# The crop's matmuls write PSUM in row order, and ScalarE delivers each unit in nine runs of 48

## The chip, the cores and the metric

The kernel runs on the 8 cores of one Trainium2 chip. Each core takes one image of the batch and runs the same program; they exchange nothing. The metric is device microseconds of the slowest core.

## The reference

For each image (128 x 128 positions, 256 channels) two layers are computed, each added to its input. The first is group normalisation and an attention over channels. The second is group normalisation again and a gate, one number per channel, that comes from the covariance of a crop of 48 x 48 positions. The part that matters here is how that covariance is formed:

```python
# layer 1, input x normalised by groups
x_sub = x[:, oh:oh + ch, ow:ow + cw, :]           # 48 x 48 positions, 256 channels
M = ch * cw                                       # 2304
xs = x_sub.reshape(b, c, M)                       # a reshape, not a transpose
I_hat = Minv * (jnp.eye(M, dtype=x.dtype) - Minv * jnp.ones((M, M), dtype=x.dtype))
cov = jnp.einsum('bcm,mn,bdn->bcd', xs, I_hat, xs)
...                                               # Newton steps for the root, two small convolutions
return y * x                                      # y: 256 gates in (0, 1)
```

The reshape takes the crop in its own order (row, column, channel) and cuts it into 256 rows of 2304. Since 2304 = 9 x 256, row c of `xs` is made of nine positions in sequence, 9c to 9c + 8 in the order (row, column), with all 256 channels of each. So the covariance is a sum of nine Gram products, one for each position j within its nine.

## The kernel before

The image is kept in SBUF throughout (`xs`). It is loaded with the image's rows on the partitions; at the end of the load it is transposed, so that channels are on the partitions. `part(k, a)` is that form: head (a = 0) or remainder (a = 1) in float16 of channel block k, addressed by column w and row h, with rows side by side and columns 512 elements apart.

The program has these stages: load with Gram product and channel sums (0 to about 80 us), attention weights, the crop, its Gram product, three Newton steps, four matrix vector products, the two convolutions, and the last pass, in which every pair of columns is multiplied by the final weights and stored. Between dependent steps TensorE runs steps from a table (`CHAIN`): transposes (R, T) and early products (E). In the crop's stage there are three E steps, written `fill("crop")`.

The crop is handled in 6 units of 9 rows (the last has 3) and 2 blocks of 128 output channels, so 12 products (`CROPMM`), ten of 9 x 48 = 432 columns and two of 3 x 48 = 144. For each product i:

- TensorE (`crop_product`, L897 to L907): six matmuls (two channel blocks, and head x head, remainder x head, head x remainder) add up in one bank of PSUM out of three (`CB`). The moving operand is read as 48 columns of the image with 9 neighbouring rows each, and the result is written in the same order, one element after the other. It waits until the bank's last evacuation is done (`g32_done`).
- ScalarE (L399): evacuates the bank with scale and bias into `g32`, in row order. Then (through `copy`, L329) it rounds that to float16, the heads, in `ghl`, where the nine positions j are apart and c runs contiguously. From product 3 on, the evacuation waits until VectorE has read the buffer of `g32` (`gl_done`, `gs_done`).
- VectorE: adds the nine values of each c into `gsum` (L623), waits for the heads (`gh_done`), and writes the remainders (L625), value less head, beside them.

When all twelve are through, TensorE sums the channels into a row (L820 into `ROW`, waits for `gs_done`) and forms the Gram product from `ghl` (L933, L934, waits for `gl_done`). All later stages hang on these. Product 0 stands ahead of the row product (L820 into `ROW`) from which VectorE works out the bias `nb1`, so the first evacuation can't start before that.

The shapes that the profile prints are element counts, without steps: "128x432" says nothing of how the 432 lie.

Of the kernel before, what the change touches and what calls it, by code (L numbers as in the profile page):

```python
# [7 lines left out]
ACT = mybir.ActivationFunctionType  # L8
AX = mybir.AxisListType
# [9 lines left out]
CROP = 48  # L19
CR0 = (H - CROP) // 2  # L20
M = CROP * CROP
NJ = M // C
# [33 lines left out]
CB = 3  # L56
# [66 lines left out]
def build(nc, x, gamma, w1, b1, w2, b2, out):  # L123
# [5 lines left out]
    with ctx:  # L129
        def sb(name, shape, dt=f32):  # L130
            return ctx.enter_context(nc.sbuf_tensor(name, shape, dt))

        def sem(name):
            return ctx.enter_context(nc.semaphore(name))
# [6 lines left out]
        ghl = parts[:, :].rearrange("p (k j a c) -> p k j a c", k=KB, j=NJ, a=2)  # L141
# [33 lines left out]
        g32 = sb("g32", [P, CB, UNIT_ROWS * CROP])  # L175
        gsum = sb("gsum", [P, KB, C])
# [18 lines left out]
        crop_banks = [X0, G0, G1]  # L195
# [11 lines left out]
        crop_ps, gh_done, g32_done, gl_done, gs_done = (sem(n) for n in ("crop_ps", "gh_done", "g32_done", "gl_done", "gs_done"))  # L207
# [41 lines left out]
        def part(k, a):  # L249

            return xs[:, :, :].bitcast(f16)[:, :, (2 * a + k) * P:(2 * a + k + 1) * P]
# [76 lines left out]
        def _(act):  # L328
            copy = lambda o, i: nc.scalar.activation(o, i, ACT.Copy)  # L329
# [61 lines left out]
            for i, (u, m) in enumerate(CROPMM):  # L391
                row, rows = UNITS[u]
                n, c_0, cn = rows * CROP, row * CROP // NJ, rows * CROP // NJ
                act.wait_ge(crop_ps, i + 1)
                if i >= CB:

                    act.wait_ge(gl_done, i - CB + 1)
                    act.wait_ge(gs_done, i - CB + 1)
                nc.scalar.activation(g32[:, i % CB, 0:n].rearrange("p (h w) -> p h w", h=rows),  # L399
                                     crop_banks[i % CB][:, 0:n].rearrange("p (w h) -> p h w", h=rows), ACT.Identity,  # L400
                                     bias=nb1[:, m:m + 1], scale=r1col[:, m:m + 1]).then_inc(g32_done, 1)
                act.wait_ge(g32_done, i + 1)
                copy(ghl[:, m, :, 0, c_0:c_0 + cn],
                     g32[:, i % CB, 0:n].rearrange("p (c j) -> p j c", j=NJ)).then_inc(gh_done, 1)
            fill("crop")
            act.wait_ge(e["cov"], 1)
            copy(e0[:, :], G0[:, :]).then_inc(e["c0e"], 1)
# [41 lines left out]
        def _(dve):  # L449
            v = nc.vector  # L450
            tt, ts, stt, cp = v.tensor_tensor, v.tensor_scalar, v.scalar_tensor_tensor, v.tensor_copy
# [166 lines left out]
            for i, (u, m) in enumerate(CROPMM):  # L618
                row, rows = UNITS[u]
                c_0, cn = row * CROP // NJ, rows * CROP // NJ  # L620
                g = g32[:, i % CB, 0:rows * CROP].rearrange("p (c j) -> p c j", j=NJ)
                dve.wait_ge(g32_done, i + 1)
                v.reduce_sum(gsum[:, m, c_0:c_0 + cn], g, AX.X).then_inc(gs_done, 1)  # L623
                dve.wait_ge(gh_done, i + 1)
                tt(ghl[:, m, :, 1, c_0:c_0 + cn], g.rearrange("p c j -> p j c"), ghl[:, m, :, 0, c_0:c_0 + cn],  # L625
                   ALU.subtract).then_inc(gl_done, 1)
            fill("crop")
            dve.wait_ge(e["srow_ps"], 1)
# [73 lines left out]
            ps = COL[:, C_V + KB * (mv[0] + 1):C_V + KB * (mv[0] + 2)]  # L702
# [49 lines left out]
        def _(pe):  # L752
            mm = nc.tensor.matmul

            def free_bank(n):

                before = BANK_BEFORE[n]
                if before is not None:
                    _, kind, i = ALL_STEPS[before]
                    pe.wait_ge(dict(R=r_copied, T=lT_done, E=early_done)[kind], i + 1)  # L760
                elif BANK_OF[n] in ("TP0", "TP1"):
                    pe.wait_ge(t16_copied, len(CROP_PAIRS))
# [86 lines left out]
            for gr in range(GROUPS):  # L849
# [7 lines left out]
                for t in range(AG):  # L857
                    h = hl[:, gr % HL, t, :]
# [3 lines left out]
                if gr in CROP_GROUPS:  # L862

                    for j in range(AG // 2):
                        i = CROP_GROUPS.index(gr) * (AG // 2) + j
                        if i >= 2:
                            pe.wait_ge(t16_copied, i - 1)
                        ps = TP[i % 2][:, :].bitcast(f16)
# [28 lines left out]
            def crop_product(i):  # L897
                u, m = CROPMM[i]
                row, rows = UNITS[u]
                ps = crop_banks[i % CB][:, 0:rows * CROP].rearrange("p (w h) -> p w h", h=rows)  # L900
                if i >= CB:
                    pe.wait_ge(g32_done, i - CB + 1)
                terms = [(k, w, a) for k in range(KB) for w, a in ((0, 0), (1, 0), (0, 1))]
                for j, (k, w, a) in enumerate(terms):
                    src = part(k, a)[:, CR0:CR0 + CROP, CR0 + row:CR0 + row + rows]
                    last = mm(ps, wsp[:, k, w, m * P:(m + 1) * P], src, start=(j == 0), stop=(j + 1 == len(terms)))
                last.then_inc(crop_ps, 1)  # L907
# [6 lines left out]

            row_of(MAT[:, 0:C], lambda k: onesf[:, :], lambda k: Q[:, k, :]).then_inc(e["qrow"], 1)
            crop_product(0)

            pe.wait_ge(r_copied, LAST_R + 1)
# [3 lines left out]
            for i in range(1, len(CROPMM)):  # L922
                crop_product(i)
# [5 lines left out]
            for i in range(NJ * KB):  # L929
                j, k = divmod(i, KB)  # L930
                g = ghl[:, k, j, :, :].rearrange("p a c -> p (a c)")
# [102 lines left out]
```

## Time and profile before

| | |
|---|---|
| time, median of 2 runs | 241.44 us (239.21 and 243.67) |
| the profiled execution | 239.74 us |
| its span on the slowest core (core 5) | 238.0 us |
| spans of the eight cores | 235.7 to 238.0 us |
| granted TensorE clock, mean by core | 0.993 to 1.000 |
| busy in the span: TensorE, VectorE, ScalarE, GpSimd | 222.2, 165.5, 116.5, 48.7 us |
| the crop's stage, from product 0 to the sum row | 96.36 to 117.96 us |

The profiled execution's time is 1.7 us above its span. Rows name a line of the kernel, an engine, an operation, and output <- inputs by the names in the program. A duration is that of one instruction; neighbours on an engine overlap a little, so the time from one start to the next is shorter. For matmuls the overlap is large, since their ends are modelled: six crop matmuls last 1.44 us with their tail, and the next matmul starts 1.28 us after the first.

### The profile page before, as it was taken

The page shows a single profiled execution, that of the slowest core. Times are in us where ns is not written, and L with a number is a line of the kernel's source. Part 1 is how long each engine was busy: PE and PEld are TensorE (multiplying, and loading weights), DVE is VectorE, ACT ScalarE, POOL GpSimd, SP SyncE. Part 2 cuts the span into 40 slices and gives each one's busy share as a digit, 9 for nine tenths or more (in the row PEclk, how much of TensorE's full clock was granted, in tenths as well). Part 3 has the DMA queues.
Part 4 walks back from the last instruction along what each step waited for, and adds up shares of the span by engine and source line. Part 5 has one row for each costly group of instructions (what it writes and reads, how often), then busy time and mean ns, then how long its engine had stood idle before and what let it go on. Part 6 is the DMA issues. An engine that isn't in the chain of part 4 may idle for free.

```text
span 238.0 us, 4259 instructions; the slowest of 8 cores (235.7 to 238.0 us)
## 1 busy us (share of the span) xinstructions
PE 222.2 (93%) x1760; PEld 164.9 (69%) x1760; DVE 165.5 (70%) x283; ACT 116.5 (49%) x163; POOL 48.7 (20%) x52
## 2 busy tenths in 40 slices
PE   3798999999999969998999999999999999999994
PEld 3344655655644858533858899999988788888883
DVE  4687997887992886788826688744459984555553
ACT  2559889889871494399903777754440000000000
POOL 2000000000000001100000100000099999995000
PEclk9999999999999997999999999999999999999999
DMA  6999999995000000000000000000003399999965
GB/s 154 275 311 327 318 321 344 330 329 211 3 0 0 0 3 0 0 1 3 0 0 3 0 1 3 0 0 3 0 4 131 123 382 347 335 349 338 354 270 204
DMA packets 8596, 34.36 MB, mean 144 GB/s; under 512 B 1536, under 2 KB 2048, under 8 KB 6784
## 3 DMA queue, kind: packets, MB, share of 16 engines
q1 hardware_dynamic: 7136, 28.84, 36.1%
q10 hardware_dynamic: 1440, 5.24, 6.3%
q8 instruction: 14, 0.23, 0.4%
q14 instruction: 6, 0.05, 0.1%
HBM read 17.30 MB, written 16.78 MB: 143 GB/s over the span
## 4 chain that ended last, share of the span: by engine, by line
PE 48%; DVE 10%; ACT 5%; issue 1%; DVEq 0%
PE TP L787 14%; PE G L787 6%; PE ROW L787 5%; PE X L787 3%; PE G L806 3%; DVE xs L743 2%; PE TP L769 2%; ACT parts L329 2%; PE X L806 2%; PE COL L814 2%; DVE xs L749 2%; ACT g L399 2%; PE MAT L787 2%; PE G L933 2%; DVE xs L745 2%; PE MAT L769 1%
## 5 line engine op out<-in xcount | busy, mean ns | idle before, releaser
L329 ACT ACTIVATE xs<-TP 128x1024 f16<-128x1024 f16 (+2 forms) x56 | 43.6, 812 | 21.3 <-PE TP L787 10.5
L860 PE MATMUL G<-parts 128*128 128x512 f16 x128 | 49.4, 386 | 0.0
L515 DVE TENSOR_TENSOR parts<-xs,parts 128x1024 f16<-128x1024 f32 x32 | 38.5, 1221 | 13.1 <-ACT parts L329 12.8
L861 PE MATMUL G<-parts 128*128 128x384 f16 x128 | 42.3, 331 | 0.0
L329 ACT ACTIVATE parts<-xs 128x1024 f16<-128x1024 f32 x32 | 32.6, 1065 | 10.4 <-DMA xs<-in_x 9.1
L323 POOL TENSOR_TENSOR xs<-xs,alpha 128x512 f32<-128x512 f32 x16 | 22.5, 1408 | 30.7 <-DVE beta L731 30.7
L860 PEld LDWEIGHTS G<-parts 128*128 128x128 f16 x128 | 12.7, 99 | 16.7 <-issue 4.9
L325 POOL TENSOR_TENSOR xs<-xs,beta 128x512 f32<-128x512 f32 x16 | 21.6, 1350 | 1.3
L787 PE MATMUL G<-wf,xs 128*128 128x256 f16 x180 | 21.0, 273 | 0.0
L787 PE MATMUL TP<-wf,xs 128*128 128x256 f16 x168 | 19.5, 273 | 0.2 <-DVE xs L745 0.2
L787 PEld LDWEIGHTS G<-wf,xs 128*128 128x128 f16 x180 | 17.6, 98 | 2.0
L787 PE MATMUL TP<-wsp,xs 128*128 128x256 f16 x156 | 18.8, 273 | 0.0
L520 DVE TENSOR_TENSOR accd<-accd,xs 128x1024 f32<-128x1024 f32 x15 | 18.3, 1217 | 0.0
L787 PEld LDWEIGHTS TP<-wf,xs 128*128 128x128 f16 x168 | 16.4, 98 | 2.3 <-DVE xs L745 0.5
L861 PEld LDWEIGHTS G<-parts 128*128 128x128 f16 x128 | 12.7, 99 | 7.0 <-issue 0.5
L304 POOL TENSOR_TENSOR r0col<-vecol,nhalf 128x2 f32<-128x2 f32 x1 | 0.7, 711 | 80.5 <-DVE vecol L472 80.5
L787 PEld LDWEIGHTS TP<-wsp,xs 128*128 128x128 f16 x156 | 15.3, 98 | 2.0
L745 DVE TENSOR_TENSOR xs<-G,beta 128x512 f32<-128x512 f32 x15 | 10.2, 687 | 6.8 <-PE G L787 6.8
L870 PEld LDWEIGHTS TP<-ident,parts 128*128 128x128 f16 x192 | 11.6, 98 | 3.8 <-ACT xs L329 1.8
L870 PE MATMUL TP<-ident,parts 128*128 128x128 f16 x192 | 12.9, 219 | 1.2 <-ACT xs L329 1.2
L745 DVE TENSOR_TENSOR xs<-TP,beta 128x512 f32<-128x512 f32 x14 | 9.5, 687 | 6.2 <-PE TP L787 6.2
L463 DVE TENSOR_TENSOR xs<-TP,xs 128x512 f16<-128x512 f32 x15 | 10.3, 684 | 2.8 <-ACT xs L329 2.8
(239 smaller groups left out, 351.4 us busy)
## 6 DMA issues: line engine op xcount, KB each, us to landing
xs<-in_x SPq DMA_DIRECT2D x14, 1024.0 KB, 18.3
out<-xs SPq DMA_DIRECT2D x21, 512.0 KB, 8.1
out<-xs ACTq DMA_DIRECT2D x10, 512.0 KB, 8.1
xs<-in_x SPq DMA_DIRECT2D x4, 512.0 KB, 7.6
out<-xs SPq DMA_DIRECT2D x2, 256.0 KB, 2.1
w1c<-in_L_conv_w SPq DMA_DIRECT2D x1, 256.0 KB, 20.4
w2c<-in_L_conv_w SPq DMA_DIRECT2D x1, 256.0 KB, 20.6
b1c<-in_L_conv_b SPq DMA_DIRECT2D x1, 1.0 KB, 19.5
```

What stands on the lines that cost most here:

```text
L323: g.tensor_tensor(dst, dst, both_rows(alpha), ALU.mult).then_inc(scaled_pool, 1)
L325: g.tensor_tensor(dst, dst, both_rows(beta), ALU.add).then_inc(shifted_pool, 1)
L329: copy = lambda o, i: nc.scalar.activation(o, i, ACT.Copy)
L463: tt(l, step_banks[BANK_OF[n]][:, :].rearrange("p (t c) -> p t c", t=2), h, ALU.subtract).then_inc(lT_done, 1)
L515: tt(hl[:, gr % HL, :, C:2 * C], x_g, hl[:, gr % HL, :, 0:C], ALU.subtract).then_inc(l_done, 1)
L520: tt(acc, acc, x_g, ALU.add).then_inc(accd_done, 1)
L745: tt(xs[:, 2 * q:2 * q + 2, :], obanks[i % OBANKS][:, :].rearrange("p (t c) -> p t c", t=2), both_rows(beta), ALU.add).then_inc(late_done, 1)
L787: last = mm(ps[:, t * C:(t + 1) * C], part(k, a)[:, 2 * q + t, :], w[:, k, b, :], start=(j == 0), stop=(j + 1 == len(terms)))
L806: last = [mm(ps[m], lhs[:, k, m * P:(m + 1) * P], rhs[:, k, :], start=(k == 0), stop=(k == KB - 1)) for m in range(KB)]
L860: mm(G0[:, :], h[:, 0:P], h, **io)
L861: last = mm(G1[:, 0:3 * P], h[:, P:C], h[:, P:2 * C], **io)
L870: last = nc.tensor.transpose(ps[:, b * P:(b + 1) * P], hl[:, gr % HL, 2 * j + b // 4, (b % 4) * P:(b % 4 + 1) * P], ident16[:, :])
```

## The change

Three places change, and only in how operands are addressed.

- TensorE still reads 48 columns of 9 rows, but writes the result at h x 48 + w instead of w x 9 + h. Neighbouring results are thus 48 floats (192 bytes) apart, and after nine of them the address goes back and one on.
- ScalarE's evacuation still reads PSUM at a step of nine floats and writes `g32` in one piece; what it reads is now c x 9 + j, and it leaves `g32` in the order (j, c): nine runs of 48 in place of nine rows of 48. For the last unit (3 rows) the step changes from three to nine, and the runs have 16 elements.
- The head copy, and the remainder's reading of `g32`, become contiguous instead of a step of nine floats. The channel sum, which was contiguous, reads its nine values with a step of 48 floats (16 in the last unit).

```diff
--- before.py
+++ after.py
...
-                nc.scalar.activation(g32[:, i % CB, 0:n].rearrange("p (h w) -> p h w", h=rows),
-                                     crop_banks[i % CB][:, 0:n].rearrange("p (w h) -> p h w", h=rows), ACT.Identity,
+                g = g32[:, i % CB, 0:n].rearrange("p (j c) -> p j c", j=NJ)
+                nc.scalar.activation(g, crop_banks[i % CB][:, 0:n].rearrange("p (c j) -> p j c", j=NJ), ACT.Identity,
                                      bias=nb1[:, m:m + 1], scale=r1col[:, m:m + 1]).then_inc(g32_done, 1)
                 act.wait_ge(g32_done, i + 1)
-                copy(ghl[:, m, :, 0, c_0:c_0 + cn],
-                     g32[:, i % CB, 0:n].rearrange("p (c j) -> p j c", j=NJ)).then_inc(gh_done, 1)
+                copy(ghl[:, m, :, 0, c_0:c_0 + cn], g).then_inc(gh_done, 1)
...
-                g = g32[:, i % CB, 0:rows * CROP].rearrange("p (c j) -> p c j", j=NJ)
+                g = g32[:, i % CB, 0:rows * CROP].rearrange("p (j c) -> p j c", j=NJ)
                 dve.wait_ge(g32_done, i + 1)
-                v.reduce_sum(gsum[:, m, c_0:c_0 + cn], g, AX.X).then_inc(gs_done, 1)
+                v.reduce_sum(gsum[:, m, c_0:c_0 + cn], g.rearrange("p j c -> p c j"), AX.X).then_inc(gs_done, 1)
                 dve.wait_ge(gh_done, i + 1)
-                tt(ghl[:, m, :, 1, c_0:c_0 + cn], g.rearrange("p c j -> p j c"), ghl[:, m, :, 0, c_0:c_0 + cn],
+                tt(ghl[:, m, :, 1, c_0:c_0 + cn], g, ghl[:, m, :, 0, c_0:c_0 + cn],
                    ALU.subtract).then_inc(gl_done, 1)
...
-                ps = crop_banks[i % CB][:, 0:rows * CROP].rearrange("p (w h) -> p w h", h=rows)
+                ps = crop_banks[i % CB][:, 0:rows * CROP].rearrange("p (h w) -> p w h", h=rows)
                 if i >= CB:
                     pe.wait_ge(g32_done, i - CB + 1)
```

No engine's instructions change their order. On TensorE, from the row product with `stat` ahead of product 0 through the first crop products, the program before has (the last column is the written operand's shape, runs that are not adjacent apart):

```order
L820 MATMUL ROW<-Wm,stat 128x256 x2
L787 MATMUL TP<-wsp,xs 128x256 x12
L820 MATMUL MAT<-Q,onesf 128x256 x2
L906 MATMUL X<-xs,wsp 128x432 x6
L820 MATMUL ROW<-Wm,stat 128x256 x2
L906 MATMUL G<-xs,wsp 128x432 x12
```

and the changed one, whose lines have moved up by one:

```order
L819 MATMUL ROW<-Wm,stat 128x256 x2
L786 MATMUL TP<-wsp,xs 128x256 x12
L819 MATMUL MAT<-Q,onesf 128x256 x2
L905 MATMUL X<-xs,wsp 128x48x9 x6
L819 MATMUL ROW<-Wm,stat 128x256 x2
L905 MATMUL G<-xs,wsp 128x48x9 x12
```

The same matmuls stand in the same places; only the crop's results are no longer one run of 432 but 48 groups of 9 separate elements.

## Rows read from the trace of the kernel before

**Rows 1.** the page: busy us of each engine, share of the span.

```profile
PE 222.2 (93%) x1760; PEld 164.9 (69%) x1760; DVE 165.5 (70%) x283; ACT 116.5 (49%) x163; POOL 48.7 (20%) x52
```

**Rows 2.** one stretch: length, busy PE, PEld, DVE, ACT, POOL, then clock, DMA.

```profile
96.00:118.00 22.00, 19.81 (x116) 10.79 (x115) 18.48 (x41) 18.08 (x26) 0.70 (x1) 1.00 0.00 1
```

**Rows 3.** the chain of waits in the crop: start, us, what.

```profile
104.83 0.94 DVE parts L625
105.77 0.52 DVE gsum L623
...
106.32 0.70 ACT g L399
...
113.52 0.67 PE G L906 x6
114.19 1.31 PE MAT L787 x12
115.50 2.62 PE TP L787 x24
...
119.00 0.21 PE G L933
```

**Rows 4.** timeline of PE in the crop: start, us, what.

```profile
96.36 1.44 PE L906 MATMUL X<-xs,wsp 128*128 128x432 f16 x6
97.64 1.02 PE L820 MATMUL ROW<-Wm,stat 128*128 128x256 f32 x4
98.50 2.72 PE L906 MATMUL G<-xs,wsp 128*128 128x432 f16 x12
...
117.96 1.04 PE L820 MATMUL ROW<-gsum,onesf 128*128 128x256 f32 x4
```

**Rows 5.** timeline of ACT, one period of the crop.

```profile
104.70 0.70 ACT L399 ACTIVATE g<-X,nb,r1col 128x432 f32<-128x432 f32 x1
105.43 0.98 ACT L329 ACTIVATE parts<-g 128x432 f16<-128x432 f32 x1
106.32 0.69 ACT L399 ACTIVATE g<-G,nb,r1col 128x432 f32<-128x432 f32 x1
```

**Rows 6.** timeline of DVE: the first sum, then one period.

```profile
100.67 0.60 DVE L623 TENSOR_REDUCE gsum<-g 128x48 f32<-128x432 f32 x1 [0.45 <-ACT g L399]
...
104.83 0.94 DVE L625 TENSOR_TENSOR parts<-g,parts 128x432 f16<-128x432 f32 x1 [0.18 <-ACT parts L329]
...
106.44 0.93 DVE L625 TENSOR_TENSOR parts<-g,parts 128x432 f16<-128x432 f32 x1 [0.17 <-ACT parts L329]
```

**Rows 7.** groups by form, 96.3 to 118.85: count, busy, mean ns, idle before.

```profile
L329 ACT ACTIVATE parts<-g 128x432 f16<-128x432 f32 x10 | 9.9, 986 | 0.3
L625 DVE TENSOR_TENSOR parts<-g,parts 128x432 f16<-128x432 f32 x10 | 9.3, 933 | 1.9 <-ACT parts L329 1.9
...
L623 DVE TENSOR_REDUCE gsum<-g 128x48 f32<-128x432 f32 x10 | 5.9, 594 | 0.4 <-ACT g L399 0.4
...
L399 ACT ACTIVATE g<-G,nb,r1col 128x432 f32<-128x432 f32 x6 | 4.2, 693 | 0.0
...
L399 ACT ACTIVATE g<-X,nb,r1col 128x432 f32<-128x432 f32 x4 | 2.8, 700 | 3.5 <-DVE nb L612 3.5
...
L329 ACT ACTIVATE parts<-g 128x144 f16<-128x144 f32 x2 | 0.9, 461 | 0.1
L399 ACT ACTIVATE g<-G,nb,r1col 128x144 f32<-128x144 f32 x2 | 0.9, 458 | 0.0
L625 DVE TENSOR_TENSOR parts<-g,parts 128x144 f16<-128x144 f32 x2 | 0.8, 412 | 0.0
...
L623 DVE TENSOR_REDUCE gsum<-g 128x16 f32<-128x144 f32 x2 | 0.6, 289 | 0.0
```

**Rows 8.** groups by form, 0 to 80 us: contiguous copy and subtraction.

```profile
L515 DVE TENSOR_TENSOR parts<-xs,parts 128x1024 f16<-128x1024 f32 x32 | 38.5, 1221 | 13.1 <-ACT parts L329 12.8
L329 ACT ACTIVATE parts<-xs 128x1024 f16<-128x1024 f32 x32 | 32.6, 1065 | 10.4 <-DMA xs<-in_x 9.1 <-PE G L861 1.2
```

## The prediction

> **What bounds the kernel now.** I read the page first: TensorE is busy for 222 us, 93% of the span [rows 1], so the whole program hangs on it, and the question is what sets the time of the one stretch that the change touches. The table by stretches puts that stretch at 96 to 118 us, with TensorE, VectorE and ScalarE each busy for 18 to 20 us of 22, at the full granted clock [rows 2]. An average cannot choose among three engines that are all that full, so I went to the chain of waits [rows 3]. There the crop runs as a head copy on ScalarE (L329, 0.98 [rows 5]), a remainder on VectorE (L625, 0.94), a channel sum on VectorE (L623) and the next evacuation (L399, 0.70). TensorE appears only at the end, with the last product at 113.52, and behind it three early products (1.31 and 2.62 us).
>
> One period can be read from the timelines. ScalarE starts an evacuation at 104.70, the head copy at 105.43 and the next evacuation at 106.32 [rows 5]: 1.62 us, 0.73 for the first and 0.89 for the second. VectorE's remainder starts at 104.83 and the next at 106.44 [rows 6]: also 1.61 us, since it waits for the heads. TensorE needs less: product 0 takes 1.28 us from start to start (96.36 to 97.64) [rows 4], which is 0.214 us for each of its six matmuls. So ScalarE is the bound of this stage, by about 0.3 us in each of ten periods. Behind it, TensorE has 3.93 us of early products, which it runs while the last periods drain; the sum row starts at 117.96 [rows 4].
>
> **The change, term by term.** It adds and removes no instruction and no wait. It changes four access patterns, so the costs are slopes.
>
> *Evacuation (L399).* It reads PSUM at every ninth float before and after, and writes in one piece: nothing changes. Its rows are still the most useful here: 432 elements take 696 ns (mean of 693 x6 and 700 x4), 144 take 458 [rows 7], so (696 - 458)/288 = 0.826 ns per element, with an address in PSUM that jumps 36 bytes at each one.
>
> *Head copy (L329).* It reads every ninth float of SBUF before: (986 - 461)/288 = 1.82 ns per element, with 199 ns fixed [rows 7]. Afterwards it reads in one piece. The same copy from a contiguous source takes 1065 ns for 1024 elements [rows 8], or (1065 - 199)/1024 = 0.85 ns each. That makes 0.199 + 432 x 0.00085 = 0.56 us instead of 0.99. ScalarE's period falls from 1.62 to 1.20 us.
>
> *Remainder (L625).* Before, (933 - 412)/288 = 1.81 ns per element and 152 fixed [rows 7]; the contiguous one takes 1221 for 1024 [rows 8], or 1.04 each. Afterwards: 0.152 + 0.451 = 0.60 us instead of 0.93.
>
> *Channel sum (L623).* The opposite: it read in one piece, (594 - 289)/288 = 1.06 ns per element and 137 fixed [rows 7], and afterwards it reads with a step of 48 floats. No row steps so far; the nearest are the two steps of nine, at 1.81 and 1.82. I take 1.81: 0.137 + 0.782 = 0.92 us. The floor is today's 0.59. Nothing in this trace caps it; it takes the whole gain from 1.19 us on (below). VectorE's period is then 0.92 + 0.60 less 0.17, the overlap of neighbours (0.94 long but 0.85 to the next start [rows 6], and about as much on the other side), so 1.35 us. So VectorE's total work hardly moves, and once the head copy is short VectorE, not ScalarE, paces the stage.
>
> *Crop matmuls (L906).* Their sources are unchanged (48 runs of nine), but the 432 results of each now go to PSUM with a step of 48 floats from one to the next, in 48 groups of nine. The trace has no matmul with a scattered result. From below, the cost is nothing: 0.214 us each, as now. From above, the nearest rows however far are the stepped SBUF reads at 1.82 ns per element: 0.79 us each. In between lies the one row that touches the same memory with a broken address: ScalarE's 0.826 ns per element in PSUM. That is also its pace from a contiguous source (0.85), so it may be ScalarE's own pace and not the memory's; but TensorE today delivers a column in half of that time (a 512 column matmul starts 0.21 us before the next, 0.41 ns per column [rows 3]). Is TensorE sensitive to addresses at all? It is: 432 columns from runs of nine take 0.214 us, as long as 512 columns from one piece. I take the PSUM row: 432 x 0.826 = 0.357 us for each, and 144 x 0.826 = 0.119 for those of the last unit.
>
> The Trainium skill says in "PSUM — Partial Sum Buffer", section Specifications (TRN2), that PSUM works in lines of 8 bytes and that any pattern that is not contiguous slows matmuls significantly. The same in "Advanced Engine Details and Errata", PSUM Cachelines: two consecutive elements should be adjacent. By that rule this change is slower; without it, the sum would be that of the first rival. No row of this trace shows the rule at work, as no matmul here breaks its output.
>
> **The sum.** At 0.357 a product of six takes 2.14 us instead of 1.28, more than VectorE's 1.35 and ScalarE's 1.20, so TensorE runs through without waiting for a bank: start of product 0 at 96.36; product 0, 2.14; the row product between, 0.86 (97.64 to 98.50 [rows 4]); nine more, 19.28; the two of 144 columns, 1.43; the early products, 3.93. The sum row then starts at 124.00 instead of 117.96: **+6.0 us**. The gain of 0.4 us per head copy is real but lies beneath TensorE. What follows (the Gram product of the crop, the root, the gate, the last pass) starts from that sum row in one chain and moves by the same amount: loads are over, stores have not begun. Where the 0.3 us of slack per period goes: it is eaten first, so that of 0.86 us per product only part shows. The profiled execution took 239.74 us, so 245.8. The two runs shown are 239.21 and 243.67 with median 241.44; my sum is against the profiled one, which is near the lower.
>
> **Rivals.**
>
> *The scattered result costs nothing.* For it: the array writes an address a column either way, and ScalarE's stepped access to PSUM costs it nothing over its contiguous pace. Against it: TensorE would have to write single floats at 0.41 ns each, twice as fast as any row shows for a broken address. Then VectorE paces: from its first sum at 100.67 (0.13 after the first evacuation ends) ten periods of 1.35, one short one (0.53), and the last short sum (0.40) end at 115.1, the sum row starts at 115.2, and the gain is 2.75 us: 237.0. TensorE's own floor is just below: 98.50 + 9 x 1.28 + 1.02 + 3.93 = 115.0, so no more than 3.0 us can be won whatever the others do. This is the rival on the other side, and it decides as long as 64 x (the time of one 432 column matmul) + 96.36 + 0.86 + 3.93 stays below 117.96, that is below 0.263 us per matmul.
>
> *A part of it.* TensorE pays 0.23 to 0.33 us per matmul, if only some writes fall alone: 64 x 0.28 = 17.9 gives a sum row at 119.1, +1.1 us: 240.9.
>
> *The channel sum is the loss.* If the step of 48 floats costs VectorE 2.5 ns or so per element, its sum takes 1.22 us and the period 1.22 + 0.60 - 0.17 = 1.65 us, ten times 0.03 longer than now: 240.1 with a cheap PSUM write. With a dear one it stays beneath 2.14 and changes nothing.
> The Trainium skill, "Vector Engine (DVE) Microarchitecture Reference", Measured stream behaviour, has 2.50 ns for steps of 24 words on all sources and 1.73 for far hops on one; no row here has either step.
>
> *Scattered writes cost as the stepped SBUF reads do.* 0.79 us per matmul puts the sum row at 96.36 + 0.86 + 64 x 0.79 + 3.93 = 151.7: +34, so 273.
>
> **How the numbers follow.** My forecast, a write every 0.8 ns or so, 0.50; no cost 0.30 and the channel sum as the loss 0.05; a part 0.09; much dearer 0.06. The predicted time is the first's, 245.8. Its own range is 244.7 to 248 (0.34 to 0.39 us per matmul). The range to hold 8 in 10 must reach to the no-cost case, which alone has 0.30, so it is 236.5 to 249.0, and leaves out the dear end. About 2% (4.8 us) is what a measurement of this kernel tells from no change. No case gains that: faster 0.03, for what I have overlooked. Slower by over 2% needs 0.338 us per matmul or more: most of the first case and the dear one, 0.50. Within 2% the rest, 0.47.
>
> **What would show it.** The crop matmuls' time from start to start: 0.36 us, or 0.21 if I am wrong; this decides the sign. Head copies at 0.56 us, remainders at 0.60, sums at 0.92 (1.2 would be the dear sum). TensorE without idle time in the crop, ScalarE waiting for it before each evacuation (about 0.9 us each time). The sum row at 124.0, and from there to the end the same length as before, 120 us. If TensorE still waits for evacuations, the forecast is wrong, and the stage follows VectorE.

## The result, and the profile after

The changed kernel takes 1.0274 times as long as the one before, with a 95% interval of 1.0233 to 1.0315. Its median is 246.89 us over 11 runs. Some executions of either kernel are slowed by a lower granted clock on some of the cores, and the ratio leaves them out; the others took 239.16 to 241.35 us before and 245.63 to 248.10 us after. The profiled execution took 246.09 us, with a span of 244.4 us on its slowest core, core 1.

The busy time by stretch, columns as in [rows 2]:

```profile
96.00:118.00 22.00, 22.00 (x65) 8.31 (x64) 14.57 (x33) 11.33 (x19) 0.70 (x1) 1.00 0.01 1
```

TensorE is now busy for the whole stretch. ScalarE fell from 18.08 to 11.33 us and VectorE from 18.48 to 14.57, though VectorE's instructions became hardly cheaper in sum (0.894 + 0.598 = 1.49 us a product, before 0.594 + 0.933 = 1.53): fewer of them fit into these 22 us.

The groups by form, 96.3 to 126 us, which answer to [rows 7]:

```profile
L622 DVE TENSOR_REDUCE gsum<-g 128x48 f32<-128x432 f32 x10 | 8.9, 894 | 6.2 <-ACT g L400 6.2
L624 DVE TENSOR_TENSOR parts<-g,parts 128x432 f16<-128x432 f32 x10 | 6.0, 598 | 0.0
...
L329 ACT ACTIVATE parts<-g 128x432 f16<-128x432 f32 x10 | 5.6, 563 | 0.3
L400 ACT ACTIVATE g<-G,nb,r1col 128x432 f32<-128x432 f32 x6 | 4.2, 707 | 4.2 <-DVE parts L624 3.5 <-PE G L905 0.7
...
L622 DVE TENSOR_REDUCE gsum<-g 128x16 f32<-128x144 f32 x2 | 0.8, 400 | 0.0
```

The head copy takes 563 ns where it took 986, the remainder 598 where it took 933, and the channel sum 894 where it took 594. VectorE no longer waits for the heads; it waits 6.2 us for evacuations.

TensorE's timeline, which answers to [rows 4]:

```profile
96.30 2.34 PE L905 MATMUL X<-xs,wsp 128*128 128x432 f16 x6
98.44 1.06 PE L819 MATMUL ROW<-Wm,stat 128*128 128x256 f32 x4
99.34 4.51 PE L905 MATMUL G<-xs,wsp 128*128 128x432 f16 x12
103.66 2.37 PE L905 MATMUL X<-xs,wsp 128*128 128x432 f16 x6
...
118.88 1.66 PE L905 MATMUL G<-xs,wsp 128*128 128x144 f16 x12
...
124.31 1.03 PE L819 MATMUL ROW<-gsum,onesf 128*128 128x256 f32 x4
```

No idle time stands in any of these rows. The next product begins at 103.66, so twelve matmuls take 103.66 - 99.34 = 4.32 us and one takes 0.36. From product 0 to the sum row it is now 124.31 - 96.30 = 28.01 us; before it was 117.96 - 96.36 = 21.60. **The stage is 6.41 us longer.** From the sum row to the end of the span it is 120.1 us, before 120.0. So the whole change lies in this stage, and nothing behind it gave any of it back.

ScalarE's timeline, which answers to [rows 5]:

```profile
106.06 0.71 ACT L400 ACTIVATE g<-X,nb,r1col 128x432 f32<-128x432 f32 x1 [0.87 <-DVE parts L624]
```

This wait has to be read with care. The row names VectorE's remainder as what ended it, and so do those of the products behind it. But the evacuation at 106.06 is that of product 3, and it needs the remainder of product 0, which was long written. VectorE's remainder of product 2 (105.45, 0.59 long) and TensorE's product 3 (103.66, 2.37 long) end within 0.02 us of each other, and the profile took the wrong one. ScalarE waits for matmuls.

### The profile page after: what moved, and what is told of

The parts are those of the page before. It is cut to its first block, busy times and chain, and to the rows that moved or that the text cites. A ratio compares the mean times of both kernels' runs of the same rounds, so it can differ in the third digit from the quotient of the medians.

```text
span 244.4 us, 4259 instructions; the slowest of 8 cores (242.6 to 244.4 us)
## 1 busy us (share of the span) xinstructions
PE 230.8 (94%) x1760; PEld 167.6 (69%) x1760; DVE 165.0 (68%) x283; ACT 113.3 (46%) x163; POOL 48.7 (20%) x52
## 4 chain that ended last, share of the span: by engine, by line
PE 56%; DVE 8%; ACT 2%; issue 1%; DVEq 0%
PE TP L786 13%; PE G L905 6%; PE G L786 6%; PE ROW L786 5%; PE X L905 4%; PE X L786 3%; PE G L805 3%; DVE xs L742 2%; PE TP L768 2%; PE X L805 2%; PE COL L813 2%; DVE xs L748 2%; PE MAT L786 2%; PE G L932 2%; DVE xs L744 2%; PE MAT L768 1%
## 5 line engine op out<-in xcount | busy, mean ns | idle before, releaser
L905 PE MATMUL G<-xs,wsp 128*128 128x432 f16 (+1 forms) x48 | 15.3, 493 | 0.0
L622 DVE TENSOR_REDUCE gsum<-g 128x48 f32<-128x432 f32 (+1 forms) x12 | 9.7, 812 | 6.2 <-ACT g L400 6.2
```

## Experiments

From here on "the distance" is the time from the start of product 0 to the start of the sum row: 21.60 us before, 28.01 after. In both kernels, and in every experiment for which it is given, it agrees within 0.04 us on all eight cores, whatever a core did earlier.

### TensorE's part undone

```diff
# the changed kernel
-                ps = crop_banks[i % CB][:, 0:rows * CROP].rearrange("p (h w) -> p w h", h=rows)
+                ps = crop_banks[i % CB][:, 0:rows * CROP].rearrange("p (w h) -> p w h", h=rows)
```

> The changed kernel with TensorE's result put back to w x 9 + h (432 results in one piece); ScalarE and VectorE stay as changed, so the positions of the crop fall into other rows of the covariance and only the times count. If the scattered result alone made the change slower, the crop matmuls are back at 0.214 us from start to start, VectorE paces with 1.35 us a product, the sum row starts near 115.2 and the time is 2.8 us under before (ratio 0.988). If instead the stepped channel sum or the new order on ScalarE costs the time, it stays near the changed kernel's +6.5 us (1.027).

Measured: 0.9878 of before (0.9832 to 0.9924). VectorE's timeline, and the two ends of the distance on TensorE:

```profile
104.22 0.89 DVE L622 TENSOR_REDUCE gsum<-g 128x48 f32<-128x432 f32 x1
...
105.55 0.89 DVE L622 TENSOR_REDUCE gsum<-g 128x48 f32<-128x432 f32 x1
```

```profile
98.58 1.44 PE L905 MATMUL X<-xs,wsp 128*128 128x432 f16 x6
...
117.17 1.13 PE L819 MATMUL ROW<-gsum,onesf 128*128 128x256 f32 x4 [0.18 <-DVE gsum L622]
```

VectorE runs without a gap at 1.33 us a product, and the sum row waits 0.18 us for it. The distance is 18.59 us, 3.0 less than before. So everything that the change does on ScalarE and VectorE together is a gain of 3.0 us, and TensorE's results alone turn it into a loss. TensorE itself was idle for only those 0.18 us: with its own work as it is, hardly more can be had from the other engines.

### TensorE's part alone

```diff
# the kernel before
-                ps = crop_banks[i % CB][:, 0:rows * CROP].rearrange("p (w h) -> p w h", h=rows)
+                ps = crop_banks[i % CB][:, 0:rows * CROP].rearrange("p (h w) -> p w h", h=rows)
```

> The kernel before with only TensorE's result scattered (h x 48 + w); ScalarE and VectorE as before, so the crop's positions are again permuted and only the times count. If TensorE's writes are the whole cost, 0.36 us a matmul and 2.18 us a product hide even the old 1.62 us of ScalarE: the sum row near 124.3 and the same time as the changed kernel (1.027), within 0.2 us, which also says that the shorter head copies are worth nothing there. If the cheaper head copies were won and only partly lost again, this one is slower than the changed kernel, by up to 3.9 us (1.043).

Measured: 1.0284 (1.0229 to 1.0339). These rows are of core 3, TensorE and then ScalarE:

```profile
95.46 2.34 PE L906 MATMUL X<-xs,wsp 128*128 128x432 f16 x6
...
123.47 1.03 PE L820 MATMUL ROW<-gsum,onesf 128*128 128x256 f32 x4
```

```profile
105.22 0.71 ACT L399 ACTIVATE g<-X,nb,r1col 128x432 f32<-128x432 f32 x1 [0.45 <-PE X L906]
105.96 0.98 ACT L329 ACTIVATE parts<-g 128x432 f16<-128x432 f32 x1
```

The distance is 28.01 us, that of the changed kernel to the hundredth. Here the head copy still takes 0.98 us, and ScalarE still has 0.45 us left in each product in which it waits for TensorE. Under a product of 2.17 us the 0.42 us saved per head copy are worth nothing.

### What TensorE's result costs, by its pattern

Each of the ten products of 432 columns gets a pattern of its own, in this manner (`nine` is the source as before, in runs of nine; `flat` is four columns of 108 rows):

```diff
# the kernel before, in crop_product; three of ten patterns
...
+                    if i == 1:
+                        last = mm(bank.rearrange("p (h w) -> p w h", h=rows), wt(k, w), nine(k, a), **io)
+                    if i == 2:
+                        last = mm(bank.rearrange("p (b h a) -> p a b h", a=2, h=9), wt(k, w),
+                                  nine(k, a).rearrange("p (a b) h -> p a b h", a=2), **io)
...
+                    if i == 6:
+                        last = mm(bank.rearrange("p (s w r) -> p w s r", w=4, r=2), wt(k, w),
+                                  flat(k, a).rearrange("p w (s r) -> p w s r", r=2), **io)
```

> The kernel before, each of its ten 432 column crop products with its own pattern of result and source, to be read from start to start on TensorE; the values of the crop are left meaningless. With sources in runs of nine: 0 one piece, 1 step 48, 2 step 2. With sources in runs of 108: 3 one piece, 4 step 4, 5 step 4 with every matmul overwriting instead of adding, 6 adjacent pairs then a jump, 7 fours then a jump, 8 nines then a jump, 9 pairs that start on an odd float. Theory A (a line of two floats takes one write of 0.83 ns, alone or full): 1, 2, 4, 5 at 0.36 us; 3, 6, 7 at 0.18 us, 0 at 0.214; 9 at 0.36 if lines are fixed on even floats, and 8 in between, near 0.20 (nine floats lie in five lines: 10/9). Theory B (any result that is not one piece is slow): 6, 7, 8 near 0.36 too. Theory C (the cost is a broken source together with a broken result): 4 and 6 near 0.18. Theory D (adding is what needs the time): 5 near 0.18.

TensorE's timeline. The starts are what counts, since a group's duration has the tail of its last matmul in it. The first line is pattern 0, the second the row product, then patterns 1 to 9, and last the two small products:

```profile
95.73 1.44 PE L911 MATMUL X<-xs,wsp 128*128 128x432 f16 x6
97.01 1.03 PE L820 MATMUL ROW<-Wm,stat 128*128 128x256 f32 x4
97.87 2.34 PE L913 MATMUL G<-xs,wsp 128*128 128x432 f16 x6
100.02 2.37 PE L915 MATMUL G<-xs,wsp 128*128 128x432 f16 x6
102.19 1.29 PE L918 MATMUL X<-xs,wsp 128*128 128x432 f16 x6
103.32 2.34 PE L920 MATMUL G<-xs,wsp 128*128 128x432 f16 x6
105.45 2.38 PE L922 MATMUL G<-xs,wsp 128*128 128x432 f16 x6
107.63 1.30 PE L925 MATMUL X<-xs,wsp 128*128 128x432 f16 x6
108.76 1.26 PE L928 MATMUL G<-xs,wsp 128*128 128x432 f16 x6
109.86 1.44 PE L931 MATMUL G<-xs,wsp 128*128 128x432 f16 x6
111.13 2.35 PE L934 MATMUL X<-xs,wsp 128*128 128x432 f16 x6
113.27 1.20 PE L911 MATMUL G<-xs,wsp 128*128 128x144 f16 x12
```

One matmul is (next start - start)/6:

| result | source | us per matmul |
|---|---|---|
| one piece (0) | nines | 0.213 |
| step 48 (1) | nines | 0.358 |
| step 2 (2) | nines | 0.362 |
| one piece (3) | 108 in a run | 0.188 |
| step 4 (4) | 108 | 0.355 |
| step 4, each matmul overwrites (5) | 108 | 0.363 |
| adjacent pairs on an even float, then a jump (6) | 108 | 0.188 |
| fours, then a jump (7) | 108 | 0.183 |
| nines, then a jump (8) | 108 | 0.212 |
| pairs on an odd float, then a jump (9) | 108 | 0.357 |

The starts scatter by some 0.03 us around a bank's change; that is 0.005 per matmul. Theory A holds, but for one row below, and B, C and D fall. Pairs and fours that jump cost nothing, so it isn't the jump (B). Single results cost 0.36 us from a good source too (C). Overwriting is as slow as adding (D). What counts is whether two results in sequence share one aligned pair of floats. A result that is alone in its pair costs 0.36/432 = 0.83 ns, and two that share one cost that together. Step 2 is as bad as step 48. The count of pairs fits every row but one: nine floats in sequence touch five pairs wherever they start, so pattern 8 should take 240 x 0.83 = 0.200 us, and it took 0.212; the runs leave this open.

This agrees with the lines of 8 bytes that the Trainium skill gives ("PSUM — Partial Sum Buffer", Specifications (TRN2)), but not with "any non-contiguous AP": pairs are not contiguous, and were free.

### Can pairs be had in row order?

If pairs are free, one may write row order in pairs of columns, provided that TensorE can read its source that way. One run measures sources, one is the kernel itself.

```diff
# the changed kernel
-                ps = crop_banks[i % CB][:, 0:rows * CROP].rearrange("p (h w) -> p w h", h=rows)
+                ps = crop_banks[i % CB][:, 0:rows * CROP].rearrange("p (h w r) -> p w h r", h=rows, r=2)
...
                     src = part(k, a)[:, CR0:CR0 + CROP, CR0 + row:CR0 + row + rows]
+                    src = src.rearrange("p (w r) h -> p w h r", r=2)
```

> The changed kernel, computing the reference, with the crop's columns taken two at a time: source order (pair of columns, row, column of the pair), result in pairs of neighbours in row order. If pairs are written at full pace and TensorE can take a source that jumps at each element, the matmuls are at 0.18 to 0.21 us, VectorE paces, and the time is 2.8 us under before (ratio 0.988). If the source's jumps cost what they cost ScalarE and VectorE (1.8 ns per element), a matmul takes 0.79 us, a product 4.7 us, and the time rises by about 33 us (1.14).

> A second kernel before with one pattern to a product (the values of the crop are left meaningless). It asks what sets the 0.214 us of the kernel before, where the result is in one piece: the source in runs of nine, or the array's own pace. Products: 0 runs of nine, one piece (control); 1 source two columns of the image at a time (a jump of 1024 bytes at each element), result in pairs in row order; 2 source jumping at each element, result one piece in row order; 3 four columns at a time, result in fours; 4 good source, one piece that starts on an odd float; 5 source nines, result nines then a jump; 6 good source, result nines then a jump; 7 source runs of twelve, one piece; 8 source runs of eight, 384 columns; 9 good source, result in eights, 384 columns. If a broken source is what costs 0.03 us in the control, 7 and 8 lie nearer to the pace of 2.4 columns per ns (0.18 and 0.16 us), and 1 to 3, with a jump at every element, are slow (the rows of ScalarE and VectorE put a stepped SBUF element at 1.8 ns: 0.79 us). If TensorE fetches jumping elements at its full pace, 1, 2 and 3 are at 0.18 us, and row order costs nothing by way of pairs. 4: 0.18 if only the neighbours count, 0.36 if each pair of the stream must share one line.

Measured for the kernel: 1.0492 (1.0466 to 1.0517). TensorE's timeline of it:

```profile
95.99 2.85 PE L906 MATMUL X<-xs,wsp 128*128 128x432 f16 x6
98.68 1.03 PE L819 MATMUL ROW<-Wm,stat 128*128 128x256 f32 x4
...
129.49 1.03 PE L819 MATMUL ROW<-gsum,onesf 128*128 128x256 f32 x4
```

A matmul takes 2.69/6 = 0.45 us, the distance is 33.5. My expectation was wrong at both ends: the jumps are not free, and they do not cost the 1.8 ns that VectorE and ScalarE pay, but 1.04 per element. The run with sources, core 6, TensorE's timeline (patterns 1 to 5), and then busy time and clock by stretch (columns as in [rows 2]):

```profile
96.23 2.85 PE L913 MATMUL G<-xs,wsp 128*128 128x432 f16 x6
98.91 4.51 PE L916 MATMUL G<-xs,wsp 128*128 128x432 f16 x6
103.24 4.52 PE L919 MATMUL X<-xs,wsp 128*128 128x432 f16 x6
107.59 2.35 PE L922 MATMUL G<-xs,wsp 128*128 128x432 f16 x6
109.73 2.03 PE L924 MATMUL G<-xs,wsp 128*128 128x432 f16 x6
```

```profile
98.00:101.00 3.00, 3.00 (x6) 0.54 (x5) 2.12 (x4) 2.85 (x4) 0.00 (x0) 0.96 0.01 3
101.00:103.20 2.20, 2.20 (x4) 0.37 (x3) 0.88 (x1) 0.00 (x0) 0.00 (x0) 0.50 0.00 0
103.20:107.50 4.30, 4.30 (x7) 0.74 (x6) 1.55 (x2) 1.71 (x2) 0.00 (x0) 0.50 0.00 0
```

A source that jumps at every element (2) takes 4.33/6 = 0.72 us a matmul, 1.67 ns per column, and so do four columns in turn (3). During these the granted clock fell to 0.50, which is 1.2 GHz, and so it did on all eight cores. Pattern 2, which began at 0.96, and pattern 3, all of it at 0.50, took the same 4.33 and 4.35 us, so the source and not the clock set their time. So the run can't answer pattern 4, one piece from an odd float: it took 2.14/6 = 0.357 us, but at 1.2 GHz. The next section has it again. Behind it, at 1.00 again, source runs of twelve (from 112.86 to 114.15) took 0.215 us a matmul, no less than the nines of the control, and runs of eight (114.15 to 115.13, 384 columns) 0.163, which is 0.43 ns per column where the nines take 0.49. So a broken source has a price, but not simply by the number of its breaks.

### Threes

There is another order that ScalarE can still turn into nine runs of 48. Put row 3a + b and column w at 3 x (48b + w) + a. Three results in sequence then lie side by side, and c and j remain plain steps for ScalarE (a: 1, j: 3, c within its group of 16: 27).

```diff
# the changed kernel
-                nc.scalar.activation(g, crop_banks[i % CB][:, 0:n].rearrange("p (c j) -> p j c", j=NJ), ACT.Identity,
+                nc.scalar.activation(g.rearrange("p j (a b) -> p j a b", a=rows // 3),
+                                     crop_banks[i % CB][:, 0:n].rearrange("p (b j a) -> p j a b", j=NJ, a=rows // 3), ACT.Identity,
...
-                ps = crop_banks[i % CB][:, 0:rows * CROP].rearrange("p (h w) -> p w h", h=rows)
+                ps = crop_banks[i % CB][:, 0:rows * CROP].rearrange("p (b w a) -> p w b a", b=3, a=rows // 3)
...
+                    src = src.rearrange("p w (a b) -> p w b a", b=3)
```

> The changed kernel, computing the reference, with another order in PSUM: result element for row 3a + b and column w at 3 x (48b + w) + a, so that three results in sequence lie side by side, and ScalarE can still deliver nine runs of 48 (steps 3, 1 and 27 in PSUM, which cost it nothing). If a result costs 0.83 ns per line touched and the source nothing extra, a matmul takes 0.24 us, a product 1.45: the sum row near 116.7, the time 1.2 us under before (ratio 0.995), and 7.5 us under the changed kernel. If the source's order within a column costs as e6's pairs of columns did (0.45 us), it is slower than before by 5% again.

> A third kernel before with one pattern to a product (the values of the crop are left meaningless), without stretches of very slow matmuls, so that the granted clock stays at 2.4 GHz. Products: 1 and 8: source column by column, in each the rows 0, 3, 6, then 1, 4, 7, then 2, 5, 8, result in threes that lie 144 floats apart; 2: good source, one piece from an odd float; 3: source nines, result nines then a jump; 4: the source of 1, result in one piece; 5: good source, result in threes then a jump; 6: source runs of sixteen, one piece; 7: source runs of twelve from an aligned row, one piece; 9: source three rows of one column, then the next column, result in one piece. If a result costs 0.83 ns for each line of two floats that it touches, in the order of the stream, 1, 5 and 8 take 0.24 us (two lines for three floats) and 3 at most 0.214, and 2 takes 0.18; if a line is shared only by the stream's own pairs (first and second, third and fourth), 2 takes 0.36. If the order of rows within a column costs TensorE nothing, 4 is at 0.214; if it is like e6's pairs of columns, at 0.45. 9 should be slow on the source's side, 0.3 us or more.

TensorE's timeline of the run with patterns (in order 1 to 9), at a granted clock of 1.00. Pattern 7 can't be read, as TensorE waited for ScalarE behind it:

```profile
102.32 1.74 PE L913 MATMUL G<-xs,wsp 128*128 128x432 f16 x6
103.90 1.27 PE L916 MATMUL G<-xs,wsp 128*128 128x432 f16 x6
105.00 1.44 PE L918 MATMUL X<-xs,wsp 128*128 128x432 f16 x6
106.28 2.10 PE L921 MATMUL G<-xs,wsp 128*128 128x432 f16 x6
108.21 1.62 PE L924 MATMUL G<-xs,wsp 128*128 128x432 f16 x6
109.66 1.27 PE L927 MATMUL X<-xs,wsp 128*128 128x432 f16 x6
110.88 1.27 PE L930 MATMUL G<-xs,wsp 128*128 128x432 f16 x6
112.50 2.10 PE L913 MATMUL G<-xs,wsp 128*128 128x432 f16 x6 [0.35 <-ACT g L399]
114.43 3.06 PE L933 MATMUL X<-xs,wsp 128*128 128x432 f16 x6
```

- One piece from an odd float (2): (105.00 - 103.90)/6 = 0.183 us. It costs nothing; only its two end floats are alone.
- Threes from a good source (5): 1.45/6 = 0.242, as two pairs touched per three floats give (288 x 0.83 ns).
- The source of the threes with a result in one piece (4): 0.322. Here the source is what costs. The real pattern takes 0.263 in product 1, whose rows start at 40, and 0.322 in product 8, whose rows start at 76; in the kernel of threes the first two units take the one and the next three the other. The nines show the same split, only smaller: with TensorE's part undone a matmul takes 0.213 us in the first two units and 0.202 behind them (twelve from 104.56 to 106.99). I have no rule for the source that gives both, and leave it at the numbers.
- Source runs of sixteen (6): 0.203, against 0.183 for a good source.
- Three rows of one column, then of the next (9): (117.32 - 114.43)/6 = 0.482, also the source's price.

The kernel: 1.0101 of before (1.0066 to 1.0136).

```profile
97.89 1.74 PE L907 MATMUL X<-xs,wsp 128*128 128x432 f16 x6
...
122.03 1.03 PE L820 MATMUL ROW<-gsum,onesf 128*128 128x256 f32 x4
```

The distance is 24.14 us. It wins back 3.9 of the changed kernel's 6.4 us, and is still slower than before, since in the later units 0.322 x 6 = 1.93 us a product remains above ScalarE's old 1.62. Of the two cases that I had expected, a source for nothing (0.24 us) and a source as dear as pairs of columns (0.45), neither came: it lies between them.

### Spending TensorE's slack and no more

TensorE has some 3.0 us of slack over the stage (the first experiment) and ScalarE has none. So only some products should change sides. First, two of them, scattered as in the changed kernel (ScalarE and VectorE address these two as there, too):

```diff
# the kernel before
+ROWWISE = (3, 7)
...
+                ps = crop_banks[i % CB][:, 0:rows * CROP].rearrange(
+                    "p (h w) -> p w h" if i in ROWWISE else "p (w h) -> p w h", h=rows)
```

> A kernel that computes the reference: products 3 and 7 are handled as in the changed kernel, the other ten as before. TensorE has some 3 us of slack over the stage and ScalarE none, so two scattered products (0.89 us each on TensorE) cost nothing, and each saves 0.42 us of ScalarE's time: the sum row near 117.2 instead of 118.0, the time 0.8 us under before (ratio 0.9965). If a scattered product is late for the evacuation behind it, ScalarE waits and nothing or less than nothing is left (1.000 to 1.003).

Measured: 0.9973 (0.9940 to 1.0005). The rows of TensorE:

```profile
97.03 1.44 PE L914 MATMUL X<-xs,wsp 128*128 128x432 f16 x6
...
117.80 1.06 PE L827 MATMUL ROW<-gsum,onesf 128*128 128x256 f32 x4
```

The distance is 20.77 us, 0.83 less than before, where 0.8 was expected. The time's interval just includes no change, so the gain is seen in the stage and not established in the time. Second, four products in threes, again with ScalarE and VectorE to match:

```diff
# the kernel before
+THREES = (1, 2, 3, 7)
...
+                if i in THREES:
+                    ps = ps.rearrange("p (b w a) -> p w b a", b=3, a=3)
...
+                    if i in THREES:
+                        src = src.rearrange("p w (a b) -> p w b a", b=3)
```

> A kernel that computes the reference: products 1, 2, 3 and 7 in the order of threes, the other eight as before. On TensorE a product in threes costs 0.29 us more in the first two units (0.2625 us a matmul) and 0.65 in a later one (0.322), so 1.5 us in all, of 3.0 us of slack; on ScalarE each saves 0.42 us, 1.7 in all. Worked through product by product, the sum row comes 1.5 us earlier against product 0 (20.2 us after it starts, not 21.6), and the time is 0.994 of before. The rival: products in threes leave later than the model has it and ScalarE waits for them; then the distance stays at 20.8 us or more and the time within 0.3% of before, as with two scattered products.

Measured: **0.9946 (0.9926 to 0.9967)**, faster than both kernels; against the one before it is half a per cent, small but beyond its interval.

```profile
95.95 1.44 PE L920 MATMUL X<-xs,wsp 128*128 128x432 f16 x6
...
115.88 1.05 PE L828 MATMUL ROW<-gsum,onesf 128*128 128x256 f32 x4
```

The distance is 19.93 us, 1.67 less than before, against 1.5 expected. That is a little over half of what is to be had on the other engines (3.0, the first experiment).

## Why the prediction held, and where it did not

- **The bound before** (ScalarE, with TensorE 0.3 us behind it): right. Cheaper work on ScalarE, with TensorE left alone, gave 3.0 us, where the rival without a cost had 2.75; VectorE then paced at 1.33 us a product, where I had 1.35.
- **Head copy and remainder**: 0.56 and 0.60 us predicted, 0.563 and 0.598 measured.
- **Channel sum**: I took the slope of a step of nine, 1.81 ns, for a step of 48. It is (894 - 400)/288 = 1.72, so 0.89 us rather than 0.92. The rival in which this sum eats the gain (1.22 us) is out. Of the two figures of the Trainium skill that I named ("Vector Engine (DVE) Microarchitecture Reference", Measured stream behaviour), the 1.73 for far hops is the one that this step follows.
- **Crop matmuls**: 0.357 us predicted from ScalarE's PSUM row, 0.36 measured. That the number is so near is in part luck. ScalarE takes an element in 0.85 ns from a contiguous source too, so its 0.826 said nothing of what the memory allows; I had said so and taken it all the same. The patterns showed what holds instead: TensorE writes one aligned pair of floats per 0.83 ns, full or not. The rule of the Trainium skill ("PSUM — Partial Sum Buffer", Specifications (TRN2)), which I had beside the sum, is borne out in its direction.
- **The sum**: +6.0 us predicted, +6.4 measured between the same two points. TensorE ran without a wait, as said. Product 0 took 2.14 us, but the nine others 118.88 - 99.34 = 19.54 instead of 19.28; the row product, the two small ones and the early ones were each a few hundredths longer, 0.11 together.
- **What failed** is the last step, from the sum to the time and the chances. The kernel before stood in it with two values. I added 6.0 to the profiled execution's 239.74 and wrote 245.8, which is +2.5% of that but only +1.8% of the median of 241.44 that stands beside it. So my figure, laid against the time shown, said "within 2%", while the sum and the first of the cases said slower. That median lies half way between 239.21 and 243.67, and the second is above all that the ratio compares (239.16 to 241.35). Measured is +2.7%, wholly beyond 2%. The term that was too small, 6.04 us where the stage shows 6.41, added a sixth of a per cent to this.
- **The chance** of 0.47 for "within 2%" was too high as well. It came mostly from the rival without a cost, which had 0.30 on the strength of "the array writes an address a column either way". Rows spoke against that: TensorE already slows for a source in runs of nine [rows 3, 4], and ScalarE and VectorE both pay about double for a step in SBUF [rows 7]. The run with patterns refutes it: an address of its own for each column costs 0.36 us instead of 0.19.

## What to carry to other kernels

Before a matmul's result is laid out in another order, count the aligned pairs of floats that it touches in the order of the stream, times 0.83 ns: in these runs a result alone in its pair took twice the price, and pairs and fours that jump were free. Look at its source as well, whose order has a price too (0.20 to 0.72 us a matmul here, against 0.18). Then ask whether TensorE has that much slack in this stage; where it has a part of it, move only as many products as the slack pays for. A stepped read of PSUM by ScalarE cost nothing here (0.83 ns per element, at steps of nine floats), and a stepped read of SBUF costs more: ScalarE 1.82 ns instead of 0.85, VectorE 1.72 to 1.81 instead of 1.04 to 1.06. So what can be reordered in ScalarE's read of PSUM is best reordered there.

## What the runs showed of the hardware that I had not expected

- A result in pairs that jump is as fast as one in one piece (0.188 us), one piece from an odd float too (0.183), and pairs on odd floats are as slow as singles (0.357).
- TensorE's moving operand has prices of its own: 1.67 ns per element when each one jumps by a column (1024 bytes), 1.04 when two columns take turns, 0.72 us against 0.18 for a matmul at the extreme. Within a column, taking rows in another order costs 0.26 us in the first two units and 0.32 in the next three.
- In the run with sources the granted clock fell to 0.50 (1.2 GHz), on all eight cores, in the midst of matmuls that followed each other without a gap: TensorE was busy for 2.20 of 2.20 us, and a column took it 1.67 ns. In the kernel with pairs, at 1.04 ns per column, and in the changed kernel, at 0.84, it stayed at 2.4 GHz through the crop.
